# Down products of the first layer's experts in two stretches of the inner dimension

**Profiler page.** The page is one execution under the profiler, slowest core; times in us unless marked ns, Lnnn a source line. Parts: engine busy times, 40 slices in busy tenths (PEclk is TensorE's granted clock), DMA queues, the critical chain, the costliest instruction groups (busy, mean ns, idle before and its releaser), DMA issues. The chain is left out here.

```text
span 4217.2 us, 66708 instructions
## 1 busy us (share of the span) xinstructions
PE 3661.4 (87%) x20878; PEld 3016.5 (72%) x20880; DVE 2393.1 (57%) x4749; ACT 1742.7 (41%) x3045; POOL 1924.3 (46%) x1595
## 2 busy tenths in 40 slices
PE   7699879999999999997653999999978759999998
PEld 7466568888888888886542777777767647777776
DVE  6488733333333333332775777777733357777776
ACT  2477522222222222221113565565523345555553
POOL 2588623334333343322852545545445525544543
PEclk9899989999999999998556999999989979999999
DMA  8133311111111111101861111111145411111111
GB/s 288 46 107 107 97 68 43 49 39 60 40 49 49 40 59 40 50 30 37 257 201 56 52 56 54 54 53 56 32 139 162 148 52 57 52 56 53 51 53 36
DMA packets 201059, 319.31 MB, mean 76 GB/s; under 512 B 21808, under 2 KB 143408, under 8 KB 200704
## 3 DMA queue, kind: packets, MB, share of 16 engines
q1 hardware_dynamic: 180800, 262.95, 19.5%
q0 software_dynamic: 18432, 50.36, 3.9%
q10 hardware_dynamic: 1600, 3.15, 0.2%
HBM read 179.59 MB, written 136.77 MB: 75 GB/s over the span
## 5 line engine op out<-in xcount | busy, mean ns | idle before, releaser
L1106 POOL TENSOR_TENSOR m_ht_lo<-m_act,m_ht_hi 128x492 fp32r<-128x492 f32 x320 | 399.0, 1247 | 931.2 <-DVE m_ht_hi L1056 931.2
L1142 ACT ACTIVATE m_gate<-m_pG,m_gate_bias 128x492 f32<-128x492 f32 x320 | 215.1, 672 | 977.8 <-PE m_pG L1191 956.0
L1062 DVE SCALAR_TENSOR_TENSOR m_prod<-m_pH,m_cols,m_gate 128x492 f32<-128x492 f32 x320 | 233.5, 730 | 582.7 <-ACT m_gate L1142 455.4
L1206 PE MATMUL m_pO<-m_w_hi,m_ht_hi 128*123 128x256 f32 x1280 | 369.9, 289 | 48.6 <-POOL m_ht_lo L1106 47.7
L1206 PE MATMUL m_pO<-m_w_hi,m_ht_lo 128*123 128x256 f32 x1280 | 359.0, 280 | 0.0
L1206 PE MATMUL m_pO<-m_w_lo,m_ht_hi 128*123 128x256 f32 x1280 | 358.6, 280 | 0.0
L1892 POOL TENSOR_TENSOR mb_seg_hi<-mb_da_hi,mb_upto 128x1024 fp32r<-128x1024 f32 x64 | 120.8, 1888 | 407.3 <-DVE mb_yz L1998 364.3
L1892 POOL TENSOR_TENSOR mf_seg_hi<-mf_da_hi,mf_upto 128x1024 fp32r<-128x1024 f32 x64 | 120.8, 1888 | 401.8 <-DVE mf_yz L1998 360.5
L1206 PEld LDWEIGHTS m_pO<-m_w_hi,m_ht_hi 128*123 128x123 f32 x1280 | 235.1, 184 | 65.5 <-POOL m_ht_lo L1106 64.1
L1191 PE MATMUL m_pH<-m_xt_hi,m_w_hi 128*128 128x492 f32 x640 | 247.2, 386 | 10.7 <-issue 10.7
L1191 PE MATMUL m_pG<-m_xt_lo,m_w_hi 128*128 128x492 f32 x640 | 251.7, 393 | 0.0
(11 more groups left out here) (456 smaller groups left out, 10784.5 us busy)
## 6 DMA issues: line engine op xcount, KB each, us to landing
m_raw<-in_w_experts SPq DMA_DIRECT2D x32, 768.0 KB, 4.8
dram_buf<-zeros SPq DMA_DIRECT2D x41, 480.0 KB, 7.7
m_x_in<-dram_buf SPq DMA_DIRECT2D x40, 492.0 KB
dram_out<-m_out SPq DMA_DIRECT2D x40, 492.0 KB
dram_xt<-c_xt SPq DMA_DIRECT2D x32, 512.0 KB, 4.9
mf_xt<-dram_xt SPq DMA_DIRECT2D x64, 256.0 KB, 2.7
mb_xt<-dram_xt SPq DMA_DIRECT2D x64, 256.0 KB, 2.7
dram_buf<-zeros SPq DMA_DIRECT2D x32, 320.0 KB, 3.6
```

The source lines that it names most:

```text
L1062: v.scalar_tensor_tensor(out=prod[hc % 2][:], in0=pH[hc % 2][:], scalar=cols[:, 0, bass.ds(e, 1), hc:hc + 1].rearrange("p o c -> p (o c)") ...
L1106: p.tensor_tensor(ht[1][:, hc, :], act_f[hc % 2][:], ht[0][:, hc, :].bitcast(F32), ALU.subtract).then_inc(h_low.sem, 1)
L1142: a.activation(gate[hc % 2][:], pG[hc % 2][:], ACT.Identity, bias=gate_bias[u][:, hc:hc + 1]).then_inc(gated.sem, 1)
L1206: last = t_.matmul(pO[half][0:GP, t, :], ht[a][:, hc, sub * GP:(sub + 1) * GP], pj(b, u, hc), start=(n == 0), stop=(n == 3 * HC - 1))
```

**Starting point.**

| what | us |
|---|---|
| median of 3 runs | 4220.11 |
| lowest and highest | 4219.9, 4232.31 |
| the profiled execution's own time | 4219.12 |
| its span in the profile | 4217.2 |
| first to last start of a down product | 578.8 to 1975.4 |
| PE busy, share of the span | 3661.4, 87% |
| DVE, ACT, POOL busy | 2393.1, 1742.7, 1924.3 |

**Computes.**

```python
# E = 8 experts, C = 256 channels, H = 1024 hidden; 8 * 614 / 8 rows of each expert are taken together
h = jnp.einsum('eti,eih->eth', einp2, w_c_fc) + b_c_fc
g = jnp.einsum('eti,eih->eth', einp2, w_gate) + b_gate
o = jnp.einsum('eth,eho->eto', jax.nn.silu(h * g), w_c_proj) + b_c_proj
```

**Patch.** For each half, the row sets t = 0 and t = 1 are now first taken through chunks 0 to 5 one after the other, and then both through chunks 6 and 7. The waits of row set 0 on `h_low` are the same, each ahead of the same chunk's matmuls. The number and the form of the matmuls are the same. `start` is now set on the first matmul of a half alone, and `stop` on its last alone.

```diff
+        LATE_HC = 2
...
                     for half in range(2):
                         pe.wait_ge(added.sem, added.at(it.g - 1, half + 1))
-                        for t in range(2):
-                            n = 0
-                            sub = half * 2 + t
-                            for hc in range(HC):
-                                if sub == 0:
-                                    pe.wait_ge(h_low.sem, h_low.at(it.g, hc + 1))
-                                for a, b in PARTS:
-                                    last = t_.matmul(pO[half][0:GP, t, :], ht[a][:, hc, sub * GP:(sub + 1) * GP], pj(b, u, hc),
-                                                     start=(n == 0), stop=(n == 3 * HC - 1))
-                                    n += 1
+                        for stretch in (range(HC - LATE_HC), range(HC - LATE_HC, HC)):
+                            for t in range(2):
+                                sub = half * 2 + t
+                                for hc in stretch:
+                                    if sub == 0:
+                                        pe.wait_ge(h_low.sem, h_low.at(it.g, hc + 1))
+                                    for n, (a, b) in enumerate(PARTS):
+                                        last = t_.matmul(pO[half][0:GP, t, :], ht[a][:, hc, sub * GP:(sub + 1) * GP], pj(b, u, hc),
+                                                         start=(t == 0 and hc == 0 and n == 0), stop=(t == 1 and hc == HC - 1 and n == 2))
                         last.then_inc(down.sem, 1)
```

**Predicted.** With PE taken as the bound, all saved time should reach the end: 4220 us less up to 68 us of waits and restarts, less a little for short slack, gives 4156 us, range 4146 to 4176.

**Effect.** The kernel now needs 1.6% less time.

The median went from 4222.87 us (4 runs) to 4153.99 us (4 runs, 4149.49 to 4163.37). The ratio is 0.9836, with a 95% interval of 0.9812 to 0.986: about 69 us faster. The profiled execution took 4152.7 us, with a span of 4150.7 us.

The account below looks back on a forecast made before the run.

Parts of the forecast that it names:

- What bounds the phase: In the changed phase PE sets the pace, busy 1346.36 of 1395 us; DVE, ACT and POOL each under 500 us.
- What a wait costs: Down products: 47.7 us idle in 78 waits, plus 0.16 us and 0.10 us for each wait, about 68 us.
- That each of the two waits can be priced by itself: One item's chunks 6 and 7: 0.35 and 1.13 us lost, plus 0.2 us for restarts, 1.7 us an item.
- The room: At chunk 7: the last low part is there at 1186.04, 0.6 us before it is needed.
- The 4 us that were held back from the forecast: Down products: a little taken off the saving of up to 68 us, for items where the slack falls short.
- Nothing added: Same matmuls and waits; both row sets still end half 0 together, so DVE's bias addition comes no later.
- The granted clock: PE's clock in the phase of the kernel before, given as 1.00.

Follow-up runs that it names:

- half 0 alone: Half 0 in the two stretches of the change, half 1 row set by row set as before; 4160.09 us, ratio 0.9847 against the kernel before.
- chunk 7 late: Both halves through chunks 0 to 6, then chunk 7, where the change splits before chunk 6; 4178.97 us, ratio 0.9887 against the kernel before.
- chunks 2 to 7 late: Both halves through chunks 0 and 1, then 2 to 7, where the change splits before chunk 6; 4197.74 us, ratio 0.9935 against the kernel before.

**Why the prediction came out.**

The main cause is shown: TensorE no longer stands still for the low parts of an item's last two chunks, 6 and 7, because row set 1's matmuls of chunks 0 to 5 now stand ahead of them. At the median item the step ahead of chunk 6 fell from 0.49 to 0.11 us and the one ahead of chunk 7 from 1.24 to 0.12. The down products took 67.0 us less in the profiled pair, whose spans differ by 66.5; the median fell by 69 us, with an interval of 59 to 79.

- **What bounds the phase.** Said: PE, busy for 1346 of 1395 us, with its one loss in the waits for the last low parts. Held: after the change PE (TensorE) is busy for 1321.7 of 1325 us and the other engines no more than before.
- **What a wait costs.** Said: 47.7 us of idle time in the list of waits stands for 68 us, since each wait also hides 0.16 us behind the modelled duration of a matmul (0.28 us against a step of 0.12) and costs 0.10 us of restart. Held: the down products fell from 524.6 to 457.6 us, 67.0. In both kernels the starts of these matmuls lie 0.12 us apart at the median under durations of 0.28 us, and over the 78 waits of the kernel before the step behind the restart is 0.22 us at the median. Whoever had taken the 47.7 us alone would have been 19 us short.
- **That each of the two waits can be priced by itself.** In the one item that was read, chunk 6 cost 0.35 us and 0.10 us of restart, 18 us over 40 items. With only chunk 7 moved behind row set 1, the down products took 18.9 us more than with both moved.
- **The room.** Said: the last low part is there 0.6 us before chunk 7 needs it. Measured: 0.55 us from the low part's end to chunk 7's first matmul at the median item, and PE follows a low part by 0.05 us where it has to wait, so 0.50 us of room. With 6 of row set 1's 18 matmuls (0.71 us) fewer ahead of chunk 7, the down products took 12.9 us more in a single run; with 12 fewer, 39.0 us more. The first is what the room leaves open: 0.71 less 0.50 us, plus 0.10 us of restart, are 0.31 us an item, and 0.29 us were measured at the median item. The 4 us that were held back from the forecast for items whose low part comes too late were not needed: one wait of 0.2 us was left.
- **Nothing added.** Said: same matmuls, no bias addition later. Held: at the median item VectorE starts to add the bias of half 0 6.05 us after the item's first down matmul, where it was 7.72 us before. The order in which the matmuls go, with one start mark per PSUM buffer, has no price and no gain of its own in the down products: with the new order in the second half alone they took 525.6 us beside 524.6, all 78 waits were there, and the kernel took 4221.96 us beside 4222.97 us (ratio 0.9994, 0.9983 to 1.0005). With it in the first half alone the kernel took 4160.09 us (ratio 0.9847) and kept the whole gain of the down products.
- **The granted clock.** Said: 1.00 over the phase before. Held: 1.00 after as well, with PE idle for 3.3 us in place of 48.6. The chance of 0.02 stood for a kernel slower by over 0.3%, and the ratio is 0.9836.
- **What was missing.** The up products, on which nothing was said, fell by 6.8 us. Every other item's 96 up matmuls took 21.75 us before and 21.44 us after. The step that changed most is the one behind the second matmul on `m_xt_lo` of each group of six, 247 ns at the median before and 223 after in those items; the other five moved by up to 10 ns either way. These 19 items make 5.9 of the 6.8 us. No experiment isolated it. In the pair of profiles it was offset by 6.7 us in other phases, which is within what these differ by from one execution to the next. That the forecast of 4156 us lies 2 us from the measured 4153.99 is thus luck in part: it stood for a fall of 64 us from a median of 4220, 73.2 us came in the phase, 6.7 us were lost elsewhere in that pair, and the median of the kernel before came out 2.8 us higher.

That matmuls of row set 1, which were ready, did not go ahead on their own is seen in the kernel before, where in one item no matmul starts for 1.25 us, between 1184.85 and 1186.10, although row set 1 had six chunks of work at hand. At the median item that step is 1.24 us.

Both row sets are now open at once in one PSUM buffer of 2 KB a partition (2 x 256 f32). That only the first matmul there carries the start mark is the author's choice: each kernel with both row sets open at once has the one mark, and no run shows what a second one would do.

**What to carry to other kernels.**

Where an engine stands at a wait though later work is ready, as TensorE did here with a step of 1.24 us ahead of chunk 7 at the median item, look at what stands behind the instruction that waits: independent work there is cover, free in this case, and it needs to last until the last operand is there. Here 18 matmuls of 0.118 us, 2.1 us, were put in and left 0.50 us of room, so that about 1.6 us were needed; with 12 matmuls (1.4 us) 12.9 us of the loss came back over 40 items, and with 6 matmuls (0.7 us) 39.0 us. Price a wait of TensorE from start to start, since here the modelled duration hid 0.16 us of each gap and the first step behind it was 0.22 us in place of 0.12.

Look too at which instruction really needs what is waited for. In this kernel the wait for a chunk's low part stands ahead of the chunk's first matmul, and of its three only the third reads `m_ht_lo`; the two before it, 0.24 us, could cover a part of each wait. No run tried it.

**What the runs showed of the hardware that was not expected.**

The same 96 matmuls, with the same forms and operands, run at two paces. The timeline of the kernel before, in an item (the 17th) of the slower kind:

```profile
1127.30 0.39 PE L1191 MATMUL m_pH<-m_xt_hi,m_w_lo 128*128 128x492 f32 x1
1127.52 0.39 PE L1191 MATMUL m_pH<-m_xt_hi,m_w_hi 128*128 128x492 f32 x1
1127.75 0.41 PE L1191 MATMUL m_pH<-m_xt_lo,m_w_hi 128*128 128x492 f32 x1
1127.99 0.39 PE L1191 MATMUL m_pH<-m_xt_hi,m_w_lo 128*128 128x492 f32 x1
1128.22 0.38 PE L1191 MATMUL m_pG<-m_xt_hi,m_w_hi 128*128 128x492 f32 x1
```

The same matmuls of the same item in the kernel after:

```profile
1098.94 0.38 PE L1192 MATMUL m_pH<-m_xt_hi,m_w_lo 128*128 128x492 f32 x1
1099.16 0.38 PE L1192 MATMUL m_pH<-m_xt_hi,m_w_hi 128*128 128x492 f32 x1
1099.38 0.39 PE L1192 MATMUL m_pH<-m_xt_lo,m_w_hi 128*128 128x492 f32 x1
1099.60 0.39 PE L1192 MATMUL m_pH<-m_xt_hi,m_w_lo 128*128 128x492 f32 x1
1099.83 0.39 PE L1192 MATMUL m_pG<-m_xt_hi,m_w_hi 128*128 128x492 f32 x1
```

The step behind the second matmul on `m_xt_lo` is 0.24 us in the one and 0.22 in the other. Such a step comes 16 times in an item; with the smaller shifts of the other steps, both ways, each six matmuls take 0.02 us more, which makes the 0.3 us of an item. The pace alternates from item to item. It was the slower one in four of the seven kernels profiled (the kernel before, half 0 alone, chunk 7 late, chunks 2 to 7 late) and goes with no part of the change that was tried. In the phase it is worth some 6 us of 4150. Whether it stands in the medians is not shown: the variant with the second half alone has the faster pace in its trace and a median only 1.0 us under the kernel before (interval 7 less to 2 more), while the one with the first half alone has the slower pace and a median 6 us above the whole change. Differences of that size between two variants of this kernel should not be put down to their waits without looking at it.
